# Cross-attention block: context products of odd steps at their end, first stack refill ahead of the spread reciprocals, K's tokens ahead of the scaling

## What was changed

In odd steps the context product comes after slot 3 where it came after slot 1. SP issues `fill_stack(b + 1, 0)` ahead of `spread_inverse(b - 1)`. POOL makes K's tokens ahead of `ctx_split`, Q's behind it. Some transposes and V tiles change slots, and the two halves of `wo` move from slots (9, 3) and (11, 3) to (11, 1) and (12, 2).

```diff
--- before.py
+++ after.py
@@ -62,18 +62,18 @@
 
 
 
-    A_AT = {(0, 2): [("v", 0, 3), ("t_out", 1, "k", 0), ("t_out", 1, "k", 1)],
-            (1, 1): [("t_out", 1, "q", 0)], (1, 3): [("t_out", 1, "q", 1)],
+    A_AT = {(0, 2): [("v", 0, 3), ("t_out", 1, "k", 0)],
+            (1, 1): [("t_out", 1, "k", 1), ("t_out", 1, "q", 0)], (1, 3): [("t_out", 1, "q", 1)],
             (2, 2): [("proj", 1, "k", 0)], (3, 1): [("proj", 1, "q", 0)],
             (3, 3): [("proj", 1, "k", 1)], (4, 2): [("proj", 1, "q", 1)],
-            (5, 3): [("t_in", 2, "k", 0)], (6, 2): [("t_in", 2, "k", 1)],
-            (7, 1): [("t_in", 2, "q", 0)], (7, 3): [("t_in", 2, "q", 1)],
-            (13, 3): [("v", 1, 0)], (14, 2): [("v", 1, 1)], (15, 3): [("v", 1, 2)]}
+            (5, 1): [("t_in", 2, "k", 0)], (6, 2): [("t_in", 2, "k", 1)],
+            (7, 1): [("t_in", 2, "q", 0)], (8, 2): [("t_in", 2, "q", 1)],
+            (14, 2): [("v", 1, 0)], (15, 1): [("v", 1, 1)], (15, 3): [("v", 1, 2)]}
     D_AT = {(1, 1): [("max", 0, 1)], (5, 1): [("max", 0, 2)], (9, 1): [("max", 0, 3)], (13, 1): [("max", 1, 0)],
-            (9, 3): [("wo", -1, 0), None], (11, 3): [("wo", -1, 1), None]}
+            (11, 1): [("wo", -1, 0), None], (12, 2): [("wo", -1, 1), None]}
 
     def context_after(s):
-        return 2 if s % 2 == 0 else 1
+        return 2 if s % 2 == 0 else 3
 
     A_BANKS, D_BANKS = 4, 3
     A_START = [("t_in", 0, n, half) for n in "kq" for half in range(2)]
@@ -411,11 +411,11 @@
                         load_ctx(b - 1)
                     if not last:
                         spill_q(b + 1)
-                    if not first:
-                        spread_inverse(b - 1)
                     store_pv(b, 0)
                     if not last:
                         fill_stack(b + 1, 0)
+                    if not first:
+                        spread_inverse(b - 1)
                     if load_more:
                         load(b + 3, "k")
                     if not first:
@@ -547,21 +547,22 @@
                         pool.tensor_tensor(split[1], raw, split[0].bitcast(F32), ALU.subtract
                                            ).then_inc(ffw_split, 1)
 
-                def tokens(b):
-                    for n in "kq":
-                        inv_std(b, n)
-                        normalise(b, n)
+                def tokens(b, n):
+                    inv_std(b, n)
+                    normalise(b, n)
 
                 def batch(b, first=False, tokens_more=True, load_more=True):
                     ln_split(b + 1, "k")
                     ln_split(b + 1, "q")
                     kq_split(b + 1)
+                    if tokens_more:
+                        tokens(b + 2, "k")
                     if first:
                         split_ffw_weights()
                     else:
                         ctx_split(b - 1)
                     if tokens_more:
-                        tokens(b + 2)
+                        tokens(b + 2, "q")
                     if load_more:
                         add_pos(b + 3, "k")
                         add_pos(b + 3, "q")
@@ -583,7 +584,8 @@
                 pool.wait_ge(table, DMA)
                 add_pos(1, "k")
                 add_pos(1, "q")
-                tokens(1)
+                tokens(1, "k")
+                tokens(1, "q")
                 add_pos(2, "k")
                 add_pos(2, "q")
                 batch(0, first=True)
```

## The program it belongs to

```python
q = layer_norm(transpose(zt_prev + pos), ln_q_g, ln_q_b)
kv = layer_norm(transpose(za + pos), ln_kv_g, ln_kv_b)
Q, K, V = split(q @ Wq), split(kv @ Wk), split(kv @ Wv)
attn = einsum('bhqd,bhkd->bhqk', Q, K) / sqrt(DH)
ctx = einsum('bhqk,bhkd->bhqd', softmax(attn), V)
r = merge(ctx) @ Wo + q
h = layer_norm(r, ffn_ln_g, ffn_ln_b)
out = gelu(h @ W1 + b1) @ W2 + b2 + r
```

## Baseline

| what | before |
|---|---|
| time, median of 3 runs | 1267.65 us (1265.84 to 1268.32) |
| the profiled execution: its time, its span | 1268.0 us, 1266.2 us |
| busy share PE, DVE, ACT, POOL | 92%, 74%, 67%, 45% |
| mean granted TensorE clock | 0.978 |
| first `max_scores` of the next batch (step 9), in two neighbouring batches | at 535.31 and 596.15 us: 60.84 us a batch |
| issue of the reciprocals' store, issue of their spread | 581.77 and 583.36 us |
| DVE waits for PE's tile to take the maximum of, window 400 to 800 us | 71.4 us, 97 times |

### Profiler output for the unedited kernel

One profiled execution on the slowest core, in us unless ns is written; L12 is line 12 of the kernel. 1 busy time (PEld: TensorE's weight loads), 2 busy tenths in 40 slices (PEclk: granted clock), 3 DMA queues, 4 the chain that ended last, 5 costly groups with the idle time before them and its releaser, 6 DMA issues.

```text
span 1266.2 us, 26219 instructions
## 1 busy us (share of the span) xinstructions
PE 1165.1 (92%) x6656; PEld 632.8 (50%) x6656; DVE 932.6 (74%) x1870; ACT 850.5 (67%) x1574; POOL 568.3 (45%) x644
## 2 busy tenths in 40 slices
PE   4789999999999999999999999999999977999998
PEld 3443444444444444444444444444443336788886
DVE  6757687878787878787887878787868825666664
ACT  2156767777777776776767677777776874667664
POOL 5265454555546464646464646474542113222221
PEclk9688999999999999999999999999999988999999
DMA  4717394847585758575766666675748521222221
GB/s 149 133 44 126 77 178 92 161 100 154 108 152 110 153 118 143 132 126 135 120 143 128 132 133 137 116 145 107 122 100 144 137 70 59 100 81 81 84 67 67
DMA packets 77329, 147.77 MB, mean 117 GB/s; under 512 B 17904, under 2 KB 21488, under 8 KB 75248
## 3 DMA queue, kind: packets, MB, share of 16 engines
q1 hardware_dynamic: 72000, 145.27, 54.2%
q10 hardware_dynamic: 5296, 2.11, 0.6%
HBM read 53.49 MB, written 42.47 MB: 76 GB/s over the span
## 4 chain that ended last, share of the span: by engine, by line
PE 65%; SPq 8%; DMA 7%; DVE 7%; ACT 6%; issue 5%; ACTq 1%; POOL 0%; DVEq 0%; POOLq 0%
PE pv_ps L1061 15%; PE a_bank L1050 10%; PE a_bank L999 7%; PE d_bank L1040 6%; SPq L340 5%; ACT probs L657 5%; DMA stacks<-parts 5%; PE a_bank L1118 5%; PE a_bank L1007 4%; PE d_bank L1027 4%; DVE neg_max L782 3%; PE a_bank L988 2%; PE pv_ps L1139 2%; PE a_bank L1123 2%; PE d_bank L1139 2%
## 5 line engine op out<-in xcount | busy, mean ns | idle before, releaser
L782 DVE TENSOR_REDUCE neg_max<-d_bank 128x1 f32<-128x512 f32 x1024 | 651.3, 683 | 190.3 <-PE d_bank L1040 188.9
L657 ACT ACTIVATE probs<-a_bank 128x512 f32<-128x512 f32 x1024 | 547.6, 604 | 192.9 <-PE a_bank L1050 156.2
L1040 PE MATMUL d_bank<-stacks 48*128 48x512 f32 x1024 | 380.4, 465 | 19.1 <-DMA stacks<-parts 12.8
L1050 PE MATMUL a_bank<-stacks 50*128 50x512 f32 x1024 | 354.4, 438 | 4.7 <-DMA stacks<-m_both 4.3
L1061 PE MATMUL pv_ps<-probs,v_ones 128*32 128x512 f32 x2048 | 275.2, 610 | 42.0 <-ACT probs L657 42.0
L1050 PEld LDWEIGHTS a_bank<-stacks 50*128 50x128 f32 x1024 | 163.9, 186 | 160.8 <-ACT probs L657 88.4
L1040 PEld LDWEIGHTS d_bank<-stacks 48*128 48x128 f32 x1024 | 169.4, 188 | 66.1 <-DVE neg_max L782 38.1
L505 POOL CAST ln_parts_k<-ln_k 128x512 fp32r<-128x512 f32 x30 | 18.4, 615 | 216.9 <-PE a_bank L1050 191.7
L1061 PEld LDWEIGHTS pv_ps<-probs,v_ones 128*32 128x32 f32 x2048 | 40.5, 108 | 134.7 <-ACT probs L657 90.6
L527 POOL TENSOR_TENSOR ctx_raw<-ctx_raw,inv_sum 128x512 f32<-128x512 f32 x32 | 40.4, 1284 | 112.0 <-DMA inv_sum<-inv_scratch 112.0
L717 ACT ACTIVATE stacks<-a_bank,b_col 128x512 fp32r<-128x512 f32 x64 | 44.2, 691 | 65.8 <-PE a_bank L1123 65.4
(11 more groups left out here) (111 smaller groups left out, 1594.7 us busy)
## 6 DMA issues: line engine op xcount, KB each, us to landing
stacks<-parts SPq DMA_DIRECT2D x384, 128.0 KB, 4.4
ctx_scratch<-pv_sb SPq DMA_DIRECT2D x128, 128.0 KB, 3.4
kv_in<-in_ctx_dram SPq DMA_DIRECT2D x16, 512.0 KB, 4.9
x_in<-in_x_dram SPq DMA_DIRECT2D x16, 512.0 KB, 4.8
q_scratch<-ln_q SPq DMA_DIRECT2D x16, 512.0 KB, 5.3
ctx_raw<-ctx_scratch SPq DMA_DIRECT2D x32, 256.0 KB
inv_sum<-inv_scratch SPq DMA_DIRECT2D x32, 256.0 KB
q_res<-q_scratch SPq DMA_DIRECT2D x16, 512.0 KB, 5.3
```

The lines of the kernel that those rows point to most:

```text
L657: act.activation(probs[:, s % 2, j, :], a_tile("sc", b, s, j)[:, :], ACT.Exp, scale=SCALE).then_inc(a_taken, 1)
L782: dve.tensor_reduce(neg_max[:, g % 2, column(j ^ 1, c):column(j ^ 1, c) + 1], d_tile("mx", b, q, j)[:, :], AX_X, ALU.max, negate=True).the ...
L1040: pe.matmul(ps[:, :], q_rows[:, c * P:(c + 1) * P], k_rows, start=True, stop=True).then_inc(d_made, 1)
L1050: pe.matmul(ps[:, :], k_rows[:, c * P:(c + 1) * P], q_rows, start=True, stop=True).then_inc(a_made, 1)
```

## Forecast, written ahead of the run

PE, ACT and DVE were taken to run in lockstep, none full, so waits count: 3.8 us new wait less 1.6 and 1 us, 1.2 us a batch over 14 to 15 batches, gives 1284 us (1247 to 1308 in 8 of 10).

## On the chip

New time over old: 1.0742, so slower.

The changed kernel took 1364.42 us (median of 4 runs, 1358.2 to 1364.58) against 1267.88 us: ratio 1.0742, 95% interval 1.0716 to 1.0769. It is 96.5 us slower. The profiled execution took 1358.2 us, its span 1356.4 us, with a mean granted clock of 0.937 where it was 0.978.

A forecast was written before the change was run, and what follows sets the result against it.

The forecast's parts named there:

- the new wait: PE at slot (11, 1) stands for late `ctx_parts` before `wo`: some 3 to 4 us a batch, about 3.8 in the sum.
- TensorE reaches slot (11, 1) about 2 us sooner: Without `wo`'s first half (1.6 us and its bank) PE is at slot (11, 1) about 602 rather than 604.3.
- K's tokens fit in before the reciprocals arrive: On POOL, K's tokens are made before `ctx_raw` is ready, about 599.5 rather than 589.4; no cost set for them.
- The context product's 2.6 us of waiting a batch are won: PE's wait for the exponentials, some 2.6 us a batch, mostly goes; 1.6 us counts, from slot (11, 1) to the next projections.
- About 1 us that the pipeline catches up: Per batch, 1 us taken off the new wait's cost because the pipeline catches up.
- TensorE's clock: The prediction's sum for a batch has no term for a change of this clock.
- The first refill is issued sooner: On SP's queue the first refill can start 1.7 us sooner, but PE stood only 0.43 us for it.
- The way to a faster kernel that the prediction named: Store and spread land 2 us or more sooner, `wo`'s wait vanishes, 2 us a batch stays saved: 1240 us; faster 0.31.

## Afterwards

### Why the prediction was wrong

It forecast 1284 us, slower by 17, with 1308 us as its upper bound; the kernel took 1364.4 us, slower by 96.5. That is 1.2 us a batch forecast and, over 15 batches, 6.4 measured. The direction and the new wait were right. What failed is the rest of the sum: the two gains set against the wait (1.6 us a batch at the context product, 1 us by catching up) did not come, and the moved slots, K's tokens and a lower clock were put at nothing.

**The main cause, and what each part costs.** The largest single part is the refill ahead of the spread, 41 us: the reciprocals go out behind six refill issues, the scaled context `ctx_parts` is ready 22.0 us after POOL's last split of the projections instead of 10.5, and TensorE starts the output projection 0.1 us behind it in every steady batch. Step by step from the kernel before (1268 us): the new slots alone 1296.5 us; with the contexts at slot 3 as well 1304.6; with K's tokens ahead of the scaling 1323.6; with the refill ahead of the spread 1364.4. In another order: new slots and both new queue orders, with the contexts left at slot 1, took 1348.8 us. In these two orders 52 to 60 of the 96 us come from the two queue orders, 28 from the slots, 8 to 16 from the contexts. These shares hold for these orders only, as the parts act on each other. With the old slots and queues, moving the contexts alone cost at least 119 us (1387.8 us in the quickest run). And with the refill ahead but K's tokens back behind the scaling the kernel took 1406.0 us, so that the refill alone costs 101 us on top of the new slots and contexts, and the tokens ahead win 42 back.

- *The new wait, 3 to 4 us in each batch, because the output projection would come before its data.* Right in mechanism. The wait itself came to 40.8 us, 2.7 a batch, and to 4.1 us where TensorE arrived at full clock. That the two queue orders added 52 us to the kernel that otherwise had its slots alone, 3.5 us for each of 15 batches, agrees in part by luck, as this holds falls of the clock too. The time from the last split to the end of the scaling was taken as 20.8 us (its own terms add up to 20.6) and was 22.0. Until the spread could be issued I took 2 to 3 us; behind the refills it was 3.7 us (565.47 to 569.13), where it had been 1.6.
- *TensorE reaches slot (11, 1) about 2 us sooner, as half of the projection is gone from its way.* Half of it came, and it was no gain. With the slots alone and at full clock the context product of that slot started 5.4 to 5.5 us after the transpose in (9, 1), against 6.5 to 6.8 before. But from there to (13, 1) it took 10.2 us instead of 8.1, since the projection had mostly lain under VectorE's work and now stands where VectorE waits 1.4 us for each half of it (0.2 at most and 0.5 before). The sum held no cost for the slots at all; alone they cost 28 us.
- *K's tokens fit in before the reciprocals arrive.* Right: POOL still stood 3.2 us for these. But the sum left out what POOL's work does to VectorE: beside it the two small operations that split the maxima took 0.48 and 0.49 us instead of 0.17, and TensorE's wait for them at (9, 1), 0.4 to 0.8 us with the tokens in their old place, was 1.0 us with the tokens ahead and 1.5 us in the changed kernel.
- *The context product's 2.6 us of waiting a batch are won, 1.6 us of it for good.* The wait did vanish (42.0 to 1.4 us), but the gain did not come. The transposes of the maxima stand in slot 1 of steps 1, 5, 9 and 13. The context product in front of them had covered VectorE's last maximum and its split. Without it TensorE stood 13.0 us in 400 us for these, up to 1.5 us at a time; with the contexts alone put back to slot 1 no such wait was left. That this is the way the contexts do harm was tested: with contexts and slots changed, moving the transposes behind the context product (and the placing of the maxima by half a step) took the time from 1304.6 to 1271.9 us. That is also 25 us, or 1.6 us a batch, under the slots alone. So the predicted gain may be there once the transposes move, but the transposes were not moved with the contexts left at slot 1, and a part of the 25 us may be theirs.
- *About 1 us that the pipeline catches up.* Not seen. The other three stretches of a batch took 47.0 us after and 46.4 before.
- *TensorE's clock.* The sum took every product at the durations of before. In the stretch with the projection the granted clock was 1.00 before and 0.69 to 0.92 after. Of the seven falls of the changed kernel between 400 and 800 us, four begin within 1 us after a wait of 1.5 us for the split maxima, three within about 1 us after the wait for `ctx_parts`. With the refill put back behind the spread, TensorE's wait for `ctx_parts` was gone and the clock still was 0.81: there it fell right behind a wait of 1.0 us for the split maxima. So the lower clock follows short waits at more than one place. The Trainium skill, TensorE: Matmul & The Clock Gate, section "What's actually happening", says that the gate goes by how busy the engine has been of late; the rows agree in that the falls of the changed kernel stood behind such waits. Why the clock falls in every second batch with the slots alone, where no wait at the maxima is left and none is longer than 0.6 us, stays open.
- *The first refill is issued sooner.* Right, and worth little: it was issued 1.2 us after (5, 1) instead of 2.4, against a wait of 0.43 us a batch.

The way to a faster kernel that the prediction named, store and spread landing 2 us sooner than it took, went the other way: behind the refills the spread was issued about 1 us later than it took.

### What to carry to other kernels

Where engines run in lockstep, price moved work at both ends: 1.7 us of TensorE's work taken off one stretch gained 1.0 us there and cost 2.1 us at its new place, where VectorE had to wait for it. A wait that vanishes from its row may have been the cover of another dependency in the same slot, so look at what stands right behind the moved instruction. And a small transfer that others need soon should not be issued behind a run of large ones on the same queue, even if the large ones are urgent too.

### What the runs showed of the hardware

- Small operations of VectorE on SBUF are at the mercy of GpSimd: the copy of 128x16 elements took 0.17 us beside an idle POOL, 0.48 us beside POOL's token scaling, and 1.40 us, with 2.26 us for the subtraction behind it, beside POOL's sums of 128x1024 in the kernel with K's tokens back behind the scaling. The Trainium skill, SBUF — State Buffer, section "Who interferes with whom", says that the two engines share a port pair which one of them holds for a whole instruction while the other is blocked; the trace agrees, as the 2.26 us operation ended together with the 2.35 us sum it lay beside (619.22 and 619.19 us). Maxima read from PSUM kept their mean of 0.68 us in all kernels.
- TensorE's lower clock followed short waits: in the kernel with the refill put back behind the spread, after one of 1.02 us, which ended at 557.10, each context product from 558.95 on took 1.93 us instead of 1.06 until the clock rose again. But the length of a single wait does not settle it. The kernel before showed no fall in the window 400 to 800 us, with single waits there of up to 0.8 us; with the slots alone the longest was 0.6 us, and the clock fell three times.
- From the issue of the reciprocals' store to the issue of their spread, which waits for it, it took 1.6 us with the store alone in the queue, and 3.7 us behind six transfers of 128 KB.
